# A seven-layer graph network on one core: 24 edge gathers in flight, planned by a schedule, with rows stored as high and low halves side by side

**Trace summary.** One profiled execution on the slowest core, in us unless ns is written; L12 is line 12 of the kernel. 1 busy time (PEld: TensorE's weight loads), 2 busy tenths in 40 slices (PEclk: granted clock), 3 DMA queues, 4 the chain that ended last, 5 costly groups with the idle time before them and its releaser, 6 DMA issues.

```text
span 2508.0 us, 33054 instructions
## 1 busy us (share of the span) xinstructions
PE 2216.9 (88%) x13508; PEld 1374.6 (55%) x13508; DVE 830.6 (33%) x1532; ACT 494.1 (20%) x611; POOL 1312.9 (52%) x1285
## 2 busy tenths in 40 slices
PE   5566899999999999999999999999989999898995
PEld 2455555565565655556556565566654555455452
DVE  5999822242122321223222232233452001102122
ACT  3677311121111211112111121121231000100000
POOL 2000276651677617766167761766533767437773
PEclk8567899999999999999999999999999999999997
DMA  3246455545555455544555445565354555655663
GB/s 116 94 172 205 179 180 153 157 121 169 160 187 158 131 163 168 183 151 121 166 171 188 156 134 161 170 201 180 111 177 137 191 187 179 197 178 194 231 199 79
DMA packets 225645, 410.90 MB, mean 164 GB/s; under 512 B 118911, under 2 KB 159229, under 8 KB 224718
## 3 DMA queue, kind: packets, MB, share of 16 engines
q1 hardware_dynamic: 76294, 276.35, 32.2%
q0 software_dynamic: 41040, 84.20, 12.1%
q10 hardware_dynamic: 108152, 48.16, 7.2%
HBM read 341.15 MB, written 67.44 MB: 163 GB/s over the span
## 4 chain that ended last, share of the span: by engine, by line
PE 67%; DMA 10%; DVE 10%; issue 7%; POOL 5%; ACT 1%; POOLq 0%; ACTq 0%; DVEq 0%
PE banks L1252 45%; DMA scratch<-m_rows,idxT 9%; POOL scratch L420 5%; PE banks L1332 4%; PE banks L1333 3%; PE banks L1334 3%; PE banks L1325 2%; DVE scratch L784 2%; DVE scratch L787 2%; PE banks L1326 2%; PE banks L1358 1%; PE banks L1401 1%; PE banks L1408 1%; DVE scratch L782 1%; PE banks L1244 1%
## 5 line engine op out<-in xcount | busy, mean ns | idle before, releaser
L420 POOL DMA_INDIRECT scratch<-m_rows,idxT x1260 | 1295.4, 1028 | 1061.2 <-issue 329.2
L1252 PE MATMUL banks<-ring,parts 128*128 128x448 fp8e3 (+1 forms) x4312 | 869.4, 361 | 4.3 <-ACT ring L471 1.7
L1252 PE MATMUL banks<-ring,arena 128*128 128x448 fp8e3 (+1 forms) x3234 | 646.6, 359 | 0.0
L1252 PEld LDWEIGHTS banks<-ring,parts 128*128 128x128 f16 x4312 | 421.2, 99 | 407.4 <-issue 40.1
L1252 PEld LDWEIGHTS banks<-ring,arena 128*128 128x128 f16 x3234 | 314.2, 99 | 298.5 <-issue 20.9
L1325 PE MATMUL banks<-scratch 128*128 128x128 fp8e3 x1260 | 182.3, 222 | 120.7 <-DMA scratch<-m_rows,idxT 118.6
L1325 PEld LDWEIGHTS banks<-scratch 128*128 128x128 f16 x1260 | 123.0, 98 | 165.5 <-DMA scratch<-m_rows,idxT 137.3
L1219 PE MATMUL banks<-scratch 128*128 128x125 f16 x1010 | 111.4, 286 | 86.2 <-DVE scratch L787 75.4
L1326 PE MATMUL banks<-scratch 128*128 128x128 fp8e3 x1260 | 182.0, 222 | 0.0
L526 ACT ACTIVATE arena<-banks,c_gate 128x448 f32<-128x448 f32 x70 | 44.3, 633 | 635.2 <-PE banks L1334 635.2
L1012 DVE SCALAR_TENSOR_TENSOR arena<-banks,c_hh,arena 128x448 f32<-128x448 f32 x70 | 47.9, 684 | 346.8 <-ACT arena L526 346.8
(11 more groups left out here) (220 smaller groups left out, 1825.8 us busy)
## 6 DMA issues: line engine op xcount, KB each, us to landing
ring<-pair_counts SPq DMA_DIRECT2D x136, 896.0 KB, 4.6
ring<-pair_counts SPq DMA_DIRECT2D x102, 672.0 KB, 4.5
scratch<-m_rows,idxT POOLq DMA_INDIRECT x1260
scratch<-edge_hot SPq DMA_DIRECT2D x60, 288.0 KB
pair_counts<-ring SPq DMA_DIRECT2D x3, 5600.0 KB, 16.7
ring<-pair_counts SPq DMA_DIRECT2D x28, 512.0 KB, 4.1
m_rows<-parts ACTq DMA_DIRECT2D x56, 224.0 KB
pair_counts<-arena SPq DMA_DIRECT2D x2, 5600.0 KB, 16.8
```

What stands on the lines that cost most here:

```text
L420: pool.indirect_dma_start(edge_rows[:, n % SLOTS, :], None, rows_d[layer % 2], bass.IndirectOffsetOnAxis(ap=idxT[:, i:i + 1], axis=0), bou ...
L1252: return pe.matmul(psA[:, b, 0:width], m_rows[layer % 2][:, part, t * P:(t + 1) * P], pair[:, b * H:b * H + width, r], start=t == part == ...
```

**Timings so far.**

| | before |
|---|---|
| time, median of 3 | 2514.84 us (2514.18 to 2519.05) |
| the profiled execution | 2509.22 us, span 2508.0 us |
| TensorE matmul busy | 2216.9 us, 88% of the span |
| GpSimd busy | 1312.9 us, 52% |
| VectorE, ScalarE busy | 830.6 us, 494.1 us |
| granted TensorE clock, mean | 0.933 |
| HBM read, written | 341.15 MB, 67.44 MB |

**Task.**

```python
def gnn(x, src, dst):                      # 6250 nodes x 128, 100000 edges
    h = relu(x @ enc_w1.T + b) @ enc_w2.T + b
    for w in conv_w:                       # 5 GRU steps
        m = h @ w
        agg = segment_sum(m[src], dst)     # over all edges
        h = gru_cell(agg, h)
    o = sigmoid(relu(relu(h) @ dec_w1.T + b) @ dec_w2.T + b)
    x1 = layernorm(x + o)
    # two mean layers with the same edges
    u = relu((x1 + segment_sum(x1[src], dst) / deg) @ W1 + b1)
    z = relu((u + segment_sum(u[src], dst) / deg) @ W2 + b2)
    return layernorm(x1 + z)
```

**Change tried.** Slots go from 12 to 24, and two neighbouring gathers share a semaphore and a wait. The fixed rates of `due` give way to `gather_plan`, which steps a clock through a layer and lets TensorE use a pair of gathers only behind the chunk at which it should have landed. Some stages move: in unit 0, the rows of strip 6 stand at chunk 2 instead of 4 (y as well), and the decoder stages are spread otherwise. The decoder works in `x1_s` and `x_s` where it shared `o_s` and `t_g` with the gates. The high and low halves of a tile lie side by side in SBUF, and a strip is stored by one DMA instead of two.

```diff
-SLOTS = 12
+SLOTS = 24
-FIRST_GATHER, GATHER, TILE_TIME, UNIT_TIME = 45.0, 1.3, 1.0, 49.0
...
-PLANS["gru"].update({4: at(3, sums=0, gates0=0, gates1=1, rows=3) + at(5, sums=3, gates0=3, gates1=4, rows=6),
-                     5: at(4, sums=0, gates0=0, gates1=1, rows=5), 0: at(6, sums=0, gates0=0, gates1=0, rows=4)})
-PLANS["decode"].update({4: at(3, sums=0, gates0=0, gates1=1, dec1=2, dec2=3, x1T=4) + at(5, sums=4, gates0=4, gates1=5, dec1=6, dec2=6),
-                        5: at(5, x1T=0) + at(4, sums=0, gates0=1, gates1=2, dec1=4, dec2=5, x1T=6),
-                        0: at(6, sums=0, gates0=0, gates1=0, dec1=2, dec2=3, x1T=5)})
+PLANS["gru"].update({4: at(3, sums=0, gates0=0, gates1=1, rows=3) + at(5, sums=2, gates0=3, gates1=4, rows=6),
+                     5: at(4, sums=0, gates0=0, gates1=1, rows=4), 0: at(6, sums=0, gates0=0, gates1=1, rows=2)})
+PLANS["decode"].update({4: at(3, sums=0, gates0=0, gates1=1, dec1=2, dec2=2, x1T=4) + at(5, sums=4, gates0=5, gates1=6),
+                        5: at(4, sums=0) + at(5, dec1=0, dec2=1) + at(4, gates0=2, gates1=3) + at(5, x1T=4) + at(4, dec1=5, dec2=6),
+                        0: at(6, sums=0) + at(4, x1T=1) + at(6, gates0=1, gates1=2, dec1=3, dec2=4, x1T=6)})
...
+def gather_plan(layer):
+    rows_at, delay = {"gru": ("rows", 8.0), "decode": ("dec2", 20.0), "mean1": ("y", 10.0)}.get(KINDS[layer - 1] if layer else "", ("", 0.0))
+    clock, begun, issued, used, plan = 0.0, 8.0 if layer == 0 else None, [], [], {}
+    for n in range(UNITS):
+        for c in range(STRIPS):
+            for stage, _, _ in stages(layer, n, c):
+                clock += STAGE_US.get(stage, 0.0)
+                if n == 0 and stage == rows_at:
+                    begun = clock + delay
+            clock += DENSE_US * (min(2 * CUTS[c + 1], TILES) - 2 * CUTS[c]) * DENSE[n][1] / W
+            chunks = []
+            while begun is not None and len(used) < GT * NCH:
+                i = len(used)
+                when = max(begun, issued[-1] + GATHER_US if issued else 0.0, used[i + 1 - SLOTS] if i >= SLOTS else 0.0) + GATHER_US
+                if when + LANDING_US > clock and (n, c) != (UNITS - 1, STRIPS - 1):
+                    break
+                issued += [when - GATHER_US, when]
+                chunks += [i, i + 1]
+                clock = max(clock, when + LANDING_US) + 2 * EDGE_US
+                used += [clock, clock]
+            cut = next((k for k, i in enumerate(chunks) if i % NCH == 0), len(chunks))
+            plan[n, c] = chunks[:cut], chunks[cut:]
+    return plan
+DENSE_US, GATHER_US, LANDING_US, EDGE_US = 0.765, 1.31, 10.0, 0.115
...
-        parts = sb("parts", [P, 2, NPAD], f16)
+        parts = sb("parts", [P, TILES, 2, F], f16)
...
-                    if n >= SLOTS:
-                        pool.wait_ge(s["edge_used"], n - SLOTS + 1)
+                    if n >= SLOTS and n % 2 == 0:
+                        pool.wait_ge(s["edge_used"], n - SLOTS + 2)
...
-                of = m_rows[layer % 2][:, :, row_tiles(strip)].rearrange("p h (t f) -> p h t f", f=F)
-                to = rows_d[layer % 2][row_tiles(strip), :].rearrange("(t p) (h f) -> p h t f", p=P, h=2)
-                for h in range(2):
-                    act.dma_start(to[:, h, :, :], of[:, h, :, :]).then_inc(s["rows_out"], 16)
+                of = m_rows[layer % 2][:, strip * TPS:(strip + 1) * TPS, :, :].rearrange("p t h f -> p t (h f)")
+                to = rows_d[layer % 2][row_tiles(strip), :].rearrange("(t p) x -> p t x", p=P)
+                act.dma_start(to, of).then_inc(s["rows_out"], 16)
...
-                    act.activation(t_g, o_s, ACT.Sigmoid).then_inc(s["sig_set"], 1)
+                    act.activation(x1_s, x1_s, ACT.Sigmoid).then_inc(s["sig_set"], 1)
...
-                    my.did(dve.tensor_tensor(o_s, t_g, x_s, ALU.add))
+                    my.did(dve.tensor_tensor(x_s, x1_s, x_s, ALU.add))
...
-                pe.wait_ge(edge_in[slot], 16 * (use // SLOTS + 1))
+                if k % 2 == 0:
+                    pe.wait_ge(edge_in[slot // 2], 32 * (use // SLOTS + 1))
...
-                    if i:
-                        pe.wait_ge(s["x1T_set"], i)
                     gates(q, 0)
```

More of the change, by code:

```diff
@@ L47 @@
 GT, NCH = len(GTILES), 18
-SLOTS = 12
+SLOTS = 24
 EDGE_PAD = NCH * P + P
 SCRATCH = 23904
-FIRST_GATHER, GATHER, TILE_TIME, UNIT_TIME = 45.0, 1.3, 1.0, 49.0
-POOL_DMA = ("span_in", "near2_in", "near_in0", "near_in1", "near_in2", *(f"edge_in{i}" for i in range(SLOTS)))
+POOL_DMA = ("span_in", "near2_in", "near_in0", "near_in1", "near_in2", *(f"edge_in{i}" for i in range(SLOTS // 2)))
 CH = TPS * W
@@ L78 @@
 }
-PLANS["gru"].update({4: at(3, sums=0, gates0=0, gates1=1, rows=3) + at(5, sums=3, gates0=3, gates1=4, rows=6),
-                     5: at(4, sums=0, gates0=0, gates1=1, rows=5), 0: at(6, sums=0, gates0=0, gates1=0, rows=4)})
-PLANS["decode"].update({4: at(3, sums=0, gates0=0, gates1=1, dec1=2, dec2=3, x1T=4) + at(5, sums=4, gates0=4, gates1=5, dec1=6, dec2=6),
-                        5: at(5, x1T=0) + at(4, sums=0, gates0=1, gates1=2, dec1=4, dec2=5, x1T=6),
-                        0: at(6, sums=0, gates0=0, gates1=0, dec1=2, dec2=3, x1T=5)})
+PLANS["gru"].update({4: at(3, sums=0, gates0=0, gates1=1, rows=3) + at(5, sums=2, gates0=3, gates1=4, rows=6),
[3 more added lines that the diff above has]
+                        0: at(6, sums=0) + at(4, x1T=1) + at(6, gates0=1, gates1=2, dec1=3, dec2=4, x1T=6)})
 PLANS["mean1"].update({4: at(3, sums=0, hid=1, y=2) + at(5, sums=3, hid=4, y=5),
-                       5: at(4, sums=0, hid=1, y=4), 0: at(6, sums=0, hid=1, y=4)})
-PLANS["mean2"].update({4: at(3, sums=0, mean=1) + at(5, sums=3, mean=4), 5: at(4, sums=0, mean=2), 0: at(6, sums=0, mean=2)})
+                       5: at(4, sums=0, hid=1, y=3), 0: at(6, sums=0, hid=1, y=2)})
+PLANS["mean2"].update({4: at(3, sums=0, mean=1) + at(5, sums=3, mean=4), 5: at(4, sums=0, mean=2), 0: at(6, sums=0, mean=1)})
 KINDS = ("gru",) * 4 + ("decode", "mean1", "mean2")
@@ L94, in stages @@
     return [(stage, of, strip) for when, stage, strip in PLANS[KINDS[of]][n] if when == c]
[L97 to L108, removed]
@@ L111, in tile_ends @@
-def tile_ends(n, c):
-    before, after = due(n, c)
+def gather_plan(layer):
[21 more added lines that the diff above has]
+    return plan
@@ L113, in tile_ends, with due @@
+STAGE_US = {"gates0": 3.7, "gates1": 3.7, "rows": 1.8, "dec1": 1.6, "dec2": 1.8, "x1T": 1.8, "hid": 3.2, "y": 3.6, "mean": 1.8}
+DENSE_US, GATHER_US, LANDING_US, EDGE_US = 0.765, 1.31, 10.0, 0.115
+GATHERS = [gather_plan(layer) for layer in range(7)]
+def due(layer, n, c):
+    return GATHERS[layer][n, c]
+def tile_ends(layer, n, c):
+    before, after = due(layer, n, c)
     return [i // NCH for i in before + after if i % NCH == NCH - 1]
@@ L157, in fast_path @@
         hT = sb("hT", [P, NPAD])
-        parts = sb("parts", [P, 2, NPAD], f16)
+        parts = sb("parts", [P, TILES, 2, F], f16)
         ring = sb("ring", [P, SB // 4])
         arena = sb("arena", [P, NPAD + 8 * W])
-        m_rows = (parts, arena[:, 0:NPAD].bitcast(f16).rearrange("p (a b) -> p a b", a=2))
+        m_rows = (parts, arena[:, 0:NPAD].bitcast(f16).rearrange("p (t h f) -> p t h f", h=2, f=F))
         work = arena[:, NPAD:NPAD + 8 * W].rearrange("p (a b) -> p a b", a=8)
@@ L221, in fast_path @@
         aggS, r_g, z_g, t_g, n_g, h_new = (work[:, i, :] for i in range(6))
-        d1, o_s, x_s, x1_s = (work[:, i, :] for i in (0, 4, 6, 7))
+        d1, x_s, x1_s = (work[:, i, :] for i in (0, 6, 7))
         agg_hi, agg_lo, h_hi, h_lo = (gate_in[:, i, :] for i in range(4))
@@ L225, in fast_path @@
         o_w = h1a
-        early = parts[:, :, :].rearrange("p a b -> p (a b)").bitcast(fp32)
+        early = parts[:, :, :, :].rearrange("p t h f -> p (t h f)").bitcast(fp32)
         e1 = early[:, 0:W]
@@ L273, in fast_path @@
             h_hi_set h_lo_set parts_hi parts_lo gates rz n_in n_set h_set h_kept rows_m hi_set lo_set dec1_ps
-            d1_set dec2_ps o_set sig_set x_rows v_set var_set dev_set x1_set x1_kept x1T_ps_set x1T_set rdeg_in
+            d1_set dec2_ps o_set sig_set x_rows var_set dev_set x1_set x1_kept x1T_ps_set x1T_set rdeg_in
             u_set hid1_ps h1_set y_ps y_set y_kept last_in mean_set mean_ps out_set stored
@@ L295, in row_tiles, with m_of @@
             return slice(strip * W, (strip + 1) * W)
+        def m_of(layer, part, strip):
+            return m_rows[layer % 2][:, strip * TPS:(strip + 1) * TPS, part, :]
         def q_of(layer, strip):
@@ L374, in _ @@
                             load(layer + (n + 1) // UNITS, (n + 1) % UNITS, c)
-                        for j in tile_ends(n, c):
+                        for j in (tile_ends(layer, n, c) if layer < 7 else ()):
                             if layer == 0 and j + 1 < GT:
@@ L414, in gathers @@
             def gathers(layer):
-                pool.wait_ge(s["rows_out"], 32 * STRIPS * (layer + 1))
```

(60 more changed lines are left out.)

**Effect.** New time over old: 0.9492, so faster.

| | before | after |
|---|---|---|
| time, median | 2516.95 us (4 runs) | 2391.38 us (4 runs) |
| ratio to before, 95% interval | | 0.9492, 0.9457 to 0.9526 |
| the profiled execution | 2509.22 us, span 2508.0 us | 2389.68 us, span 2387.7 us |
| TensorE busy in that span | 2216.9 us | 2171.7 us |
| TensorE waits for gathers | 118.6 us | 54.8 us |

The time fell by 5.1%, some 125 us. The layers are numbered from 0, and each is counted from its first dense matmul to that of the next; the stretches at half clock are those in which the trace grants TensorE 1.2 instead of 2.4 GHz, and the last of each kernel runs on some 2 us past its span. The kernel before was timed again beside every experiment, and its medians differ from one set to the next (2516.95, 2524.01 and 2529.35 us), so experiments are compared by their ratio to it.

What follows compares the result with a forecast made beforehand. TensorE was taken to bound the seven layers, waiting mostly for gathers not yet landed. 2514.8 - 100 - 8 + 8 + 6 = 2421, and about 6 us more from the clock gave 2415 us, range 2388 to 2455.

Steps and rivals of the forecast that it cites:

- The size of the waits, 100 us: TensorE's waits for gathers in the seven layers: 85% of 118.6 us taken as gone, 100 us.
- The use behind a planned landing takes the short waits away: TensorE's gather waits, none above 4.2 us: using gathers only after planned landings removes them, within the 100 us saved.
- Rows of strip 6 two chunks earlier: GRU layers: gathers start about 10 us sooner than some 32 us into a layer of about 317 us.
- the wait close behind the gates: Strip 6's rows close behind the gates may cost 1 to 2 us in each GRU layer, 6 in all.
- The decoder, 8 us won and 8 lost: Decoder's own buffers save about 8 us; strip 4's later decoder stalls the next layer's first chunk about 8 us.
- The single store, a microsecond or two off the path: Row store at the stream's start: one DMA saves only a microsecond or two, off TensorE's path.
- The clock of the mean layers, 0.98: Two mean layers: less idling holds the clock near 0.98 instead of 0.95, about 6 us more saved.
- the prediction's way to a slower kernel: Last tile alone behind each layer's last chunk, 7.09 us landing exposed seven times: about 2560 us; slower given 0.04.

**Why the prediction was right on the time, and where its steps missed.**

The forecast was 2415 us, between 2388 and 2455; 2391.38 us were measured, ratio 0.9492 to the kernel before. The seven layers are numbered here from 0: layers 0 to 3 are GRU steps, 4 the one with the decoder, 5 and 6 the mean layers. **The main cause is the number of slots.** With 24 slots and nothing else the kernel before took 2411.69 us, ratio 0.9563; with everything else and 12 slots it took 2517.38 us, ratio 0.9979. Before, GpSimd waited 260.3 us for slots and issued the 180 gathers of a layer in 266.3 us, 1.48 us each; with 24 slots and nothing else it took 237.0 us, 1.32 us each, and kept ahead of most of their use. (Both are of layer 2.)

**The size of the waits, 100 us.** The prediction took 85% of the 118.6 us of waits for gathers as gone. Only 63.8 us went (118.6 to 54.8), and still the whole came out larger. A wait can cost more than its length, as TensorE then runs at half clock for some microseconds. In the changed kernel, behind a wait of 3.32 us the matmuls of a gate took 0.57 to 0.72 us instead of 0.37. The profiled spans differ by 120.3 us. Of these 75.1 us are idle time of TensorE: the 63.8 us of waits for gathers and 11.3 us net of others (18.5 us of waits at gates and 9.2 us at the decoder's transposes went; others came, the longest of 9.0 us). The other 45.2 us are busy time, 2216.9 against 2171.7 us for the same matmuls. From 275 us on the half clock fell from 151.9 to 92.6 us; I estimate what that gives back at half of the 59.3 us, about 30 us. The cause of the remaining 15 us of busy time stays open. The prediction had priced the clock at 6 us, in the mean layers alone. The rule of the Trainium skill, "TensorE: Matmul & The Clock Gate", section HAM oscillation, is that waits for DMA between bursts of matmuls leave the array at its lower clock for the burst behind. The trace agrees for the wait of 3.32 us, with the granted clock of 0.66 in the five microseconds from 1085 us, and for those of 3.18 and 3.01 us in layers 1 and 3; behind one of 2.20 us in layer 2 the clock stayed full.

**"The use behind a planned landing takes the short waits away."** This step failed. With the plan replaced by the old fixed rates, all else kept, the kernel took 2352.29 us, ratio 0.9328: in the kernel as changed the plan costs about 40 us. It sets its clock behind the stages and the dense work of a chunk. But what it finds landed by then, up to the next border of a tile, goes to the list that TensorE uses ahead of those stages and that work. In layer 2 the pair for which TensorE waited 3.32 us was planned to be used 222.5 us into the layer and was asked for at 209.8 us. With those gathers used one chunk later in layers 0 to 4 the kernel took 2358.58 us, ratio 0.9325, and no wait for a gather was left in layers 1 to 4. The code of the plan stood in the diff, and reading what `chunks[:cut]` holds and when it is used would have shown it.

**Rows of strip 6 two chunks earlier.** They did start the stream earlier, about 24 instead of 31 us into a GRU layer, 7 us where 10 were forecast, and the wait close behind the gates is 0.9 us a layer, where 1 to 2 were. What was missed is what else the moved stages save. With both gates of strip 6 in one chunk TensorE had waited 2.3 us between them, and with strip 5's sums and first gate in one chunk 1.8 us at that gate. These are the kernel before's waits from 1187 to 1486 us, about one layer:

```profile
PE banks L1332 <- DVE arena L1014: 2.3, 1, 2.3
...
PE banks L1332 <- DVE gate_in L974: 1.8, 1, 1.8
```

Both are gone, and the first gathers, issued earlier, no longer hold TensorE up. With 24 slots and the fixed rates of use, putting the GRU stages back at their old chunks took the kernel from 2352.29 to 2405.75 us, ratios 0.9328 and 0.9515. So at fixed rates the moved stages are the second cause of the gain, about as large as what the plan takes away; under the plan this wasn't measured.

**The decoder, 8 us won and 8 lost.** The waits of its transposes, 9.2 us before, are gone, and one of 9.0 us for strip 4's rows has come, as forecast. First the line before, then the one behind the change:

```profile
PE banks L1388 <- DVEq L1090: 9.2, 3, 3.4
...
PE banks L1275 <- DVE arena L1029: 9.0, 1, 9.0
```

Missed was that strip 6's rows now come later: the gathers of the layer behind start 53.5 us into it instead of 37.3, and at 1.32 us each the issue of the last ends 290.7 us in, in a layer of 301.5 us. There the stream of gathers sets the end. Layers 4 and 5 together took 620.9 us with 24 slots alone, and 624.2 us in the changed kernel; these are single profiles.

**The single store, a microsecond or two off the path.** Right: with two stores the time was the same, ratio 0.9470 (0.9433 to 0.9507). The Trainium skill, "DMA: Bandwidth & Descriptors", section Specifications, asks for transfers of at least 512 bytes for line rate. The trace agrees that the 256-byte runs cost the DMA engines more (7.5% against 6.6% of their time on that queue), but nothing waited for these stores except the stream's start.

**The clock of the mean layers, 0.98.** Layer 5 has 0.97, where it had 0.95; the last layer has 0.93, as before the change. The last tile's 18 gathers stand behind all dense work there, and the last 14 are used pair by pair as they land, with 16.5 us of waits. These are the first two and the last of them:

```profile
2343.78 0.23 PE L1349 MATMUL banks<-scratch 128*128 128x128 fp8e3 x1 [2.04 <-DMA scratch<-m_rows,idxT]
2346.43 0.29 PE L1349 MATMUL banks<-scratch 128*128 128x128 fp8e3 x1 [2.25 <-DMA scratch<-m_rows,idxT]
...
2361.65 0.29 PE L1349 MATMUL banks<-scratch 128*128 128x128 fp8e3 x1 [2.66 <-DMA scratch<-m_rows,idxT]
```

From 2345.3 us to the end TensorE is at half clock. A last tile alone behind the last chunk was the prediction's way to a slower kernel; it happened in this one layer, and didn't outweigh the rest.

So the time was within the range in part by luck, for reasons that partly cancel: slots gave more than forecast, the clock behind waits and the waits at the gates of strips 5 and 6 weren't counted, and the plan cost about 40 us where it was to take waits away.

**What to carry to other kernels.**

When the producer of a stream waits for free buffers in long pieces while the consumer waits for data in short ones, first give it buffers, and run that alone. When a consumer takes work in program order, a schedule has to time each use at the place where it really stands in that order; compare planned and traced times of a few uses before trusting it. Price a short wait of TensorE with the time at half clock that may follow it.

**What the runs showed of the hardware.**

TensorE's clock was the part not expected. With the fixed rates of use and 24 slots it stayed at full clock, 2.4 GHz, for 1460.9 us on end, from 280.4 us to the wait of 8.9 us for strip 4's rows at the end of layer 4; no wait for a gather fell in between. In the changed kernel single waits of 3.0 to 3.3 us, one in each of layers 1 to 3, were each followed by 3.4 to 6.8 us at half clock, while those of 1.8 to 2.2 us in the same layers weren't. Length alone doesn't decide it: the same wait of 2.3 us between the gates of strip 6, at the start of layers 1 to 4, was followed by half clock four times out of four with the fixed rates and the old GRU stages in the changed kernel, and once in four with 24 slots alone. With 12 slots layer 2 had 21.0 us of waits for gathers and a mean clock of 0.96, against 5.5 us and 0.99 in the changed kernel.

24 slots don't mean 24 transfers under way. With the packets of the gathers' queue taken in order, 32 to a gather, the last packet of one ends 2.8 us (median over all layers) behind the start of its issue in the changed kernel and 2.6 us before. From issue to issue it is 1.32 us, so I estimate from these that some two gathers are under way at a time, and the other slots hold rows that have landed and wait for TensorE. The issue itself is as fast with 24 slots as with 12: each occupies GpSimd for 1.00 us.
